# Counting half the key blocks on ScalarE, running places in PSUM, one PSUM bank for each small product

**Profiler page.** How to read it: one execution, slowest core, us unless ns; L and a number is a source line. 1 busy time by engine, 2 the same in 40 slices (tenths; PEclk the granted TensorE clock), 3 DMA queues, 4 the chain that set the end, 5 groups by cost and what they waited for, 6 DMA issues and landing times.

```text
span 6050.4 us, 56344 instructions
## 1 busy us (share of the span) xinstructions
PE 3160.3 (52%) x14794; PEld 1973.2 (33%) x14794; DVE 3352.3 (55%) x5316; ACT 1562.1 (26%) x5020; POOL 3378.5 (56%) x3420
## 2 busy tenths in 40 slices
PE   0011000036666666646756765788865555555657
PEld 0010000012222222224444544566643443444444
DVE  9940023644444444435655765799965655555654
ACT  0000000022333332212212222233334444444443
POOL 0777777746666666577777777100025555555552
PEclk9955555579999998977777887899988888888889
DMA  4010000043333333431111111000024444444445
GB/s 169 9 36 7 22 7 6 6 73 89 88 88 89 89 88 88 84 48 28 28 26 27 29 25 28 10 10 9 10 61 115 112 117 114 119 115 119 113 113 81
DMA packets 341989, 377.32 MB, mean 62 GB/s; under 512 B 211574, under 2 KB 261944, under 8 KB 341560
## 3 DMA queue, kind: packets, MB, share of 16 engines
q0 software_dynamic: 153760, 303.39, 19.8%
q1 hardware_dynamic: 163528, 52.18, 3.9%
q10 hardware_dynamic: 24656, 21.24, 1.1%
HBM read 322.46 MB, written 54.11 MB: 62 GB/s over the span
## 4 chain that ended last, share of the span: by engine, by line
PE 34%; issue 23%; another core or an unknown queue 22%; DVE 14%; ACT 5%; DVEq 1%; ACTq 0%; DMA 0%; POOL 0%; SPq 0%; POOLq 0%
PE ps L1140 10%; PE ps L1325 6%; PE ps L1095 4%; PE ps L1231 3%; DVE acc L613 3%; ACT acc L1052 3%; PE ps L1211 2%; DVE acc L525 2%; PE ps L1305 2%; DVE room L596 1%; DVE acc L741 1%; PE ps L1192 1%; ACT acc L1061 1%; DVE acc L496 1%
## 5 line engine op out<-in xcount | busy, mean ns | idle before, releaser
L401 POOL DMA_INDIRECT sorted<-srec,spos x1564 | 1654.9, 1058 | 619.6 <-issue 487.5
L422 POOL DMA_INDIRECT acc<-t_rows,acc x880 | 837.9, 952 | 1318.2 <-DMA acc<-sorted 679.3
L1140 PE MATMUL ps<-room 128*128 128x512 f32 x1760 | 910.5, 665 | 1041.6 <-issue 605.1
L422 POOL DMA_INDIRECT room<-h_rows,rw x880 | 832.9, 946 | 548.7 <-issue 323.2
L1140 PEld LDWEIGHTS ps<-room 128*128 128x128 f32 x1760 | 351.9, 210 | 1599.5 <-issue 1049.8
L1325 PE MATMUL ps<-ws,acc 128*128 128x448 f32 x880 | 477.8, 674 | 608.7 <-ACT acc L1061 538.0
L613 DVE TENSOR_TENSOR acc<-acc,ps 128x512 f32 x440 | 300.0, 682 | 741.1 <-PE ps L1140 366.7
L842 DVE TENSOR_TENSOR acc<-acc,ps 128x768 f32<-128x768 f32 x220 | 209.6, 953 | 511.0 <-ACT rwz L1039 399.9
L1095 PE MATMUL ps<-cst,room 128*128 128x128 f32 x1862 | 337.1, 311 | 297.2 <-ACT room L938 70.2
L916 ACT ACTIVATE ps<-rw 128x12 f32<-128x12 f32 x220 | 41.2, 187 | 1489.1 <-DVE room L596 866.8
L1325 PEld LDWEIGHTS ps<-ws,acc 128*128 128x128 f32 x880 | 176.3, 222 | 757.6 <-ACT acc L1061 571.0
(11 more groups left out here) (155 smaller groups left out, 4999.3 us busy)
## 6 DMA issues: line engine op xcount, KB each, us to landing
sorted<-srec,spos POOLq DMA_INDIRECT x1564
sorted<-acc ACTq DMA_DIRECT2D x1, 14080.0 KB, 51.1
room<-h_rows,rw POOLq DMA_INDIRECT x880
acc<-sorted SPq DMA_DIRECT2D x44, 320.0 KB
acc<-t_rows,acc POOLq DMA_INDIRECT x880
srec<-in_rec POOLq DMA_DIRECT2D x46, 272.0 KB
t_rows<-base SPq DMA_DIRECT2D x49, 176.0 KB
acc<-in_x SPq DMA_DIRECT2D x1, 3920.0 KB, 62.4
```

The source lines that it names most:

```text
L401: nc.gpsimd.indirect_dma_start(out=eD[l], out_offset=bass.IndirectOffsetOnAxis(ap=spos[:, h, k:k + 1], axis=0), in_=srec[:, h, k * r:(k + ...
L422: nc.gpsimd.indirect_dma_start(out=dst, out_offset=None, in_=table, in_offset=bass.IndirectOffsetOnAxis(ap=idx, axis=0)).then_inc(done, 16)
L1140: last = t.matmul(ps[:, 2 * (s % 2) + w, :], oh[:, s % 2, 2 * w + cc, :], xu[:, t5, 2 * w + cc, 3 * V:XU], start=(cc == 0), stop=(cc == 1))
```

**Timings so far.**

| what | before |
|---|---|
| median of 3 runs | 6151.4 us (6091.31 to 6169.13) |
| the profiled execution, its own time | 6052.56 us |
| its span | 6050.4 us |
| mean granted clock of TensorE | 0.802 |
| VectorE busy | 3352.3 us (55%) |
| GpSimd busy | 3378.5 us (56%) |
| TensorE busy | 3160.3 us (52%) |
| ScalarE busy | 1562.1 us (26%) |

**Task.**

```python
edge_index = jnp.stack([src, dst])
h = jnp.maximum(_layernorm(x, axis=-1), 0.0)
x = x + _L0_gnn_ref(h, edge_index, edge_attr_4, ...)
h = jnp.maximum(_layernorm(x, axis=-1), 0.0)
x = x + _L1_gnn_ref(h, edge_index, edge_attr_4, edge_attr_16, ...)

# layer 0 (row, col = edge_index)
xj0, xj1 = _split(node_features[col])
m0, m1 = _tp(xj0, xj1, e0, e1, wm000, wm011, wm101, wm110)   # one path is x0 @ w011
agg = jax.ops.segment_sum(msgs, row, num_segments=N)
```

**Change tried.** In the first ranking VectorE counts 25 blocks by equality. ScalarE computes sign(edge - block) for 24 edges (24.5 to 47.5) with an accumulated sum, from which the number of keys below each edge follows; three VectorE operations turn these into the other counts, and a memset clears the count of block number 49. The second ranking still counts all 50 on VectorE. In both rankings the scan writes its running places to PSUM (banks 3 and 4, 5 and 6) instead of SBUF. The small products, which alternated between banks 1 and 2 and between 3 and 4, use bank 1 for the transposed nodes and bank 2 for the products. ScalarE's dummy fill of the sorted array now stands behind its signs.

```diff
-        run = [early(EC) for _ in range(2)]
+        run = [ps[:, 2 * b + 3:2 * b + 5, :].rearrange("p b f -> p (b f)")[:, 0:EC - EARLY * CH] for b in range(2)]
+        below, signs = early(NB - 1 - SPLIT), [early(EC) for _ in range(2)]
...
-                c.link(v.tensor_copy(blkf, blki.bitcast(i32)))
-
+                v.tensor_copy(blkf, blki.bitcast(i32)).then_inc(blk_ready, 1)
+                dve.wait_ge(blk_ready, l + 1)
+
+                last = (SPLIT + 1, NBE)[l]
                 v.memset(junk[:, 2:3], 0.0).then_inc(dv_cnt[l], 1)
-                for b in range(NBE):
+                for b in range(last):
                     dve.wait_ge(dv_cnt[l], b + 1)
                     v.tensor_scalar(eq[0], blkf, iota[:, ds(b, 1)], 0.0, ALU.is_equal, ALU.add,
                                     accum_out=cnt[:, ds(b, 1)]).then_inc(dv_cnt[l], 1)
-                dve.wait_ge(dv_cnt[l], NBE + 1)
-                c.inc(v.memset(junk[:, 0:1], 0.0))
-                dve.wait_ge(dv, c.n)
+                dve.wait_ge(dv_cnt[l], last + 1)
+                if l == 0:
+                    dve.wait_ge(signs_done, NB - 1 - SPLIT)
+                    n = NB - 1 - SPLIT
+                    c.link(v.tensor_scalar(below, below, 0.5, 0.5 * EC, ALU.mult, ALU.add))
+                    c.link(v.tensor_tensor(cnt[:, SPLIT + 1:NB - 1], below[:, 1:n], below[:, 0:n - 1], ALU.subtract))
+                    c.link(v.tensor_scalar(cnt[:, NB - 1:NB], below[:, n - 1:n], -1.0, float(EC), ALU.mult, ALU.add))
+                    c.link(v.memset(cnt[:, NB:NBE], 0.0))
                 v.memset(junk[:, 0:1], 0.0).then_inc(cnt_ready, 1)
...
             a = nc.scalar
+            act.wait_ge(in_c, 16)
+            act.wait_ge(blk_ready, 1)
+            for k in range(NB - 1 - SPLIT):
+                at_least(act, signs_done, k - 1)
+                a.activation(signs[k % 2], blkf, ACT.Sign, bias=cst[:, C_EDGE + k:C_EDGE + k + 1], scale=-1.0,
+                             accum_out=below[:, k:k + 1]).then_inc(signs_done, 1)
             fill(act, 1)
...
-                a.activation(x0T[g % 2][0:S, 0:n * P], ps[0:S, 1 + g % 2, 0:n * P], ACT.Copy).then_inc(x0_t_sb, 1)
+                a.activation(x0T[g % 2][0:S, 0:n * P], ps[0:S, 1, 0:n * P], ACT.Copy).then_inc(x0_t_sb, 1)
                 act.wait_ge(c_mm, g + 1)
                 a.activation(hC[:, 4 * g:4 * g + n, :].rearrange("p b (w k) -> p b w k", k=3),
-                             ps[:, 3 + g % 2, 0:n * V].rearrange("p (b w o) -> p b w o", b=n, o=1).to_broadcast((P, n, V, 3)),
+                             ps[:, 2, 0:n * V].rearrange("p (b w o) -> p b w o", b=n, o=1).to_broadcast((P, n, V, 3)),
                              ACT.Copy).then_inc(c_sb, 1)
...
             def x0_flips(g):
-                at_least(pe, x0_t_sb, g - 1)
+                at_least(pe, x0_t_sb, g)
...
             def c_rows(g):
                 pe.wait_ge(x0_t_sb, g + 1)
-                at_least(pe, c_sb, g - 1)
+                at_least(pe, c_sb, g)
```

More of the change, by code:

```diff
@@ L64 @@
 C_PAIR = 4 * P + Q
-CW = C_PAIR + S
+C_EDGE = C_PAIR + S
+SPLIT = 24
+CW = C_EDGE + NB - 1 - SPLIT
 EPS = 1e-5
@@ L140, in program @@
         in_x, in_c, in_ws = sem("in_x"), sem("in_c"), sem("in_ws")
+        blk_ready, signs_done = sem("blk_ready"), sem("signs_done")
         cnt_ready, off_ready = sem("cnt_ready"), sem("off_ready")
@@ L1109, in x0_flips @@
             def x0_flips(g):
-                at_least(pe, x0_t_sb, g - 1)
+                at_least(pe, x0_t_sb, g)
                 for b in range(4 * g, min(4 * g + 4, NB)):
-                    last = flip(ps[0:S, 1 + g % 2, (b - 4 * g) * P:(b - 4 * g + 1) * P], hS[:, b, 0:S])
+                    last = flip(ps[0:S, 1, (b - 4 * g) * P:(b - 4 * g + 1) * P], hS[:, b, 0:S])
                 last.then_inc(x0_t, 1)
@@ L1118, in c_rows @@
                 pe.wait_ge(x0_t_sb, g + 1)
-                at_least(pe, c_sb, g - 1)
+                at_least(pe, c_sb, g)
                 for k in range(min(4, NB - 4 * g)):
-                    last = t.matmul(ps[:, 3 + g % 2, k * V:(k + 1) * V], x0T[g % 2][0:S, k * P:(k + 1) * P], ws[0:S, WC:WC + V],
+                    last = t.matmul(ps[:, 2, k * V:(k + 1) * V], x0T[g % 2][0:S, k * P:(k + 1) * P], ws[0:S, WC:WC + V],
                                     start=True, stop=True)
@@ L1372, in constants @@
     c[:, C_WIN:C_WIN + Q] = np.arange(Q * P).reshape(Q, P).T
+    c[:, C_EDGE:CW] = np.arange(SPLIT, NB - 1) + 0.5
     c[:, C_PAIR:C_PAIR + S] = np.tile(np.eye(S), (P // S, 1))
```

**Effect.** Slower: a run takes 0.94% more time than it did.

| | before | after |
|---|---|---|
| median, measured beside each other (12 runs each) | 6091.36 us (6031.12 to 6169.13) | 6128.44 us (6098.12 to 6187.66) |
| ratio | | 1.0094, 95% interval 1.0052 to 1.0136 |
| measured once more on another occasion (17 and 12 runs) | 6093.39 us | 6114.85 us, ratio 1.0038, 0.9992 to 1.0084 |
| the profiled execution's own time, its span | 6052.56, 6050.4 us | 6179.26, 6177.6 us |
| mean granted clock of TensorE | 0.802 | 0.867 |

By the ratios the change makes the kernel slower, by about 57 us in the first comparison (0.94% of 6091) and about 23 us in the second (0.38% of 6093), whose interval includes no difference. The ratios count only those runs of a kernel that lie within 1.5% of its fastest, which in the first comparison leaves out 4 of the 12 runs of the kernel before and none of the kernel after.

The account below looks back on a forecast made before the run. The opening's second chain, ending at 1227.6 us, was taken to bound message gathering. Counts give 26.8 us, added operations cost about 1 us, signs hide, PSUM nothing: 24 us off. Set a little below 6151 - 24: 6115 us, range 6035 to 6195 us.

Parts of the forecast that it names:

- what the counts give: First ranking, VectorE: 25 of 50 counts removed, 25 x 1.07 = 26.8 us; four small added operations cost about 1 us.
- Both chains start some 24 us earlier: Opening: GpSimd's scatters and VectorE's path through both rankings each start some 24 us earlier, with fewer VectorE counts.
- The second chain: Opening: VectorE's first ranking, normalising, small products on ScalarE and TensorE, second ranking; ends at 1227.6 us, last by 16 us.
- booked at nothing: Running places in PSUM: some 20 us might leave GpSimd's scatters beside the second ranking, but not the ranking, which ends last.
- The rival named: Small products: 43.83 us waits begin after three or four fast groups; two more fall in, 64 us later, 6215 us.
- the longer period of a loop with one bank: Small products: one bank each adds about 1 us per group while running freely, hidden once ScalarE sits 43.83 us per group.

**Why the prediction was wrong.**

- **The forecast was about 24 us faster; the kernel became slower, by 0.94% in the first comparison and 0.38% in the second.** The main cause is in the opening: the first gather comes 17 us later in the first pair of profiles and 41 us in the second, because the 13 groups of small products end 61 us (92 us) later, and the second ranking has to wait for them. They end later because SyncE's store of the remaining positions and tables, issued at 287.1 us, now lies 0.5 us ahead of ScalarE's node stores instead of 18 us behind them. ScalarE sits 25.1 us in an issue that took 7.4 us, and two product groups instead of four are done before the stretch in which each takes 44.8 us. With SyncE's stores held until the node stores had landed, and all else of the change kept, the issue took 7.45 us, the first gather came at 1220.4 us instead of 1267.9, and the kernel was 1.43% faster than before (0.82% to 2.03%, from three runs).
- **Right: what the counts give.** For 25 counts less about 24 us were forecast; the first scatter moved by 26 us, from 132.6 to 107.0 us. A sign took 0.93 us and the reading of its sum 0.19 us, and the last sign ended at 31 us, ahead of VectorE's own counts at 34 us, so they were hidden. With the signs alone, the running places and the product banks as before, the kernel was 0.41% faster than before (0.07% to 0.76%), 25 us of 6207 us, where 24 us had been forecast for the whole change.
- **The step that failed: "Both chains start some 24 us earlier", taken as if both would then end so much earlier.** The second chain has a loop in its middle, the small products, whose speed depends on when it runs. It did not start 24 us earlier (ScalarE's first copy came 14 us earlier, 313.1 us against 327.0), and the last group ahead of the 44.8 us steps came 28 us earlier (340 us against 368), so two groups fewer fitted in between. In place of 24 us earlier, the products ended 61 us later and the second ranking 19 us later.
- **Wrong: writing the running places to PSUM was booked at nothing.** The prediction thought a gain of 20 us for GpSimd possible beside the second ranking, where the scatters stayed at 1.08 us. It came beside the first ranking, 1.182 to 0.979 us, which the prediction did not look at, and did harm: pieces of 21.8 instead of some 25.5 us brought SyncE's stores 51 us forward, from 337.8 to 287.1 us, while the node stores moved by 32. With the PSUM places and single banks but without the signs, the kernel was 1.01% slower than before (0.61% to 1.40%) and the first gather came 65 to 74 us later. The Trainium skill, page "SBUF — State Buffer", section "Who interferes with whom", says that a VectorE instruction with two SBUF inputs contends with a GpSimd instruction that reads SBUF; the predicated copy had two such inputs before and has one now. The scatters beside the first ranking agree; beside the second, no gain shows (1.075 against 1.078 us).
- **The rival named was nearly the outcome.** The prediction's way to the slower side was that two more groups fall into the slow waits, "2 x 44 - 24 = 64 us later", and that is what the products did: 61 us. Its reason, the longer period of a loop with one bank, was wrong for these two groups: with two banks again the products ended only 5 us earlier. That a free group takes about 1 us longer with one bank was right (4.9 against 3.7 us). Its size for the whole was wrong as well, since 42 of the 61 us came back: the second ranking took 475.5 us from its offsets to its end instead of 517.5. GpSimd was done at 1161 us, and from 1184 us on 20 of VectorE's scan turns took 2.85 instead of 4.2 us each, some 27 us; from the start of the last scan to the end of the ranking 6.0 us passed instead of 19.6.
- **A row misread, without effect:** the prediction took 709.3 us for ScalarE's last copy of the small products. That is the copy of the last transposed nodes; the last product is copied at 715.2 us. The second ranking waits for TensorE, which is done at 710 us.
- **The likeliest time, 6115 us, lies close to the measured 6128 us by an error that cancels:** it was set from three times of before with a median of 6151 us, where 12 give 6091 us.
- **Open:** the first gather came 29 us later in the mean of two pairs, and over all runs the means of the kernels differ by 32 and 19 us, so the opening can be all of the loss. The ratio of the first comparison, 57 us (32 to 83), is larger; whether anything of that belongs to the change, through the clock of the last stage, is not settled. The second gives 23 us (5 us faster to 51 us slower).

**What to carry to other kernels.**

Where a chain of dependent work holds a stage whose speed depends on what runs beside it, moving its start is not moving its end: line up, engine by engine, what each earlier stage will now meet. A faster engine off the path (here GpSimd) sets when another one (SyncE) issues its transfers. Order small scattered stores behind large ones by a semaphore rather than by luck, and look at an issue's own duration: 25 us in a DMA issue is time of that engine. When a median rests on three runs, widen the range on the side of the level, and keep the forecast of the difference apart from it.

**What the runs showed of the hardware.**

- **A stretch in which each instruction costs 1.4 us.** From about 305 to 345 us, by kernel, until some 22 us after the last scatter, engines go on late after what they wait for, in steps of 0.7 us, and the pace follows the number of instructions. A TensorE group of 32 took 44.8 us, at about 4 us of work, and one of 48 took 67.2 us; ScalarE's copy came 40 to 42 us after the matmuls it waited for. VectorE's turns of 4 instructions took 5.6 us and of 3 took 4.2 us. Timeline of the kernel after, one turn of the early columns, and the turns around the end of the stretch (last scatter at 1161 us):

```profile
892.34 0.58 DVE L537 TENSOR_TENSOR_SCAN ps<-ps,acc 128x170 f32<-128x170 f32 x1 [3.58 <-remote]
893.73 0.31 DVE L540 TENSOR_SCALAR acc<-acc,cst 128x170 f32<-128x170 f32 x1 [0.82 <-DVE ps L537]
893.96 0.34 DVE L542 COPY_PREDICATED acc<-acc,ps 128x170 f32<-128x170 int32 x1
894.20 0.15 DVE L544 COPY acc<-ps 128x1 f32<-128x1 f32 x1
...
1179.34 1.50 DVE L537 TENSOR_TENSOR_SCAN ps<-ps,acc 128x612 f32<-128x612 f32 x1 [0.83 <-DVE acc L542]
...
1183.53 1.50 DVE L537 TENSOR_TENSOR_SCAN ps<-ps,acc 128x612 f32<-128x612 f32 x1 [1.37 <-DVE acc L542]
...
1186.38 1.50 DVE L537 TENSOR_TENSOR_SCAN ps<-ps,acc 128x612 f32<-128x612 f32 x1
```

  That updates of semaphores are held up is inferred from this. What begins the stretch was not found. It is not the node stores, and not the scatters alone: they run for some 200 us before it without such steps. Only its end follows them, 22 us (after) and 23 us (without the signs) behind the last one. All runs here are traced executions, so whether an untraced one has it is open.
- **Small stores ahead of a large one.** Behind the positions and tables the DMA engines moved 6 to 40 GB/s of the node stores, and some 280 GB/s without them ahead, at the same busy share. Two tables of 2 KB each landed 15.8 and 18.9 us after their issue. The Trainium skill, page "DMA: Bandwidth & Descriptors", section "Specifications", names 512 bytes as the least transfer at full rate; no run here varied the size of the tables' pieces. The node rows, of 384 and 256 bytes, lie below it too and moved at some 280 GB/s when nothing was ahead of them.
